# Neighbourhood convolution and self-attention on 8 cores: who turns the feature stacks of the first block

## Chip, cores and metric

The kernel runs on all 8 cores of one Trainium2 chip. Each core takes 4 of the 32 images, and the cores exchange nothing. The metric is the device time of the slowest core in microseconds, as the median of several runs.

## The reference

x has the shape (32, 56, 56, 64). First a depthwise 3x3 convolution whose centre tap is zero is added to x; then self-attention over the 3136 positions of each image is added, scaled by gamma:

```
y = x + depthwise3x3(x, kernel with its centre tap set to 0)
f = y @ kernel_f ; g = y @ kernel_g ; h = y @ kernel_h      # 64 -> 8, 8, 64 channels
beta = softmax(g f^T) over the 3136 keys
out = gamma * (beta @ h) + y
```

## The kernel before

A core holds 4 images as 2 pairs, one image of a pair in partitions 0 to 63, the other in 64 to 127. The positions of a pair are cut into 7 chunks of 448 (8 image rows); over both pairs there are 14 blocks a of queries. The keys of a block are taken in 25 units m: 24 tiles of 128 keys and one of the last 64 (p_left). The index u = 25a + m counts units.

**One unit.** TensorE makes the scores S^T (keys x 448 queries, L605) from fg, ScalarE turns them into p by an exponential (L797), and TensorE multiplies p with h (weighted, L648). Scores run three units ahead. VectorE adds up the p tiles for the denominators (L1068 in block 0, L1104 later), from block 1 on GpSimd takes a part of them. Two banks hold scores, so scores(u) wait for exp(u - 2).

**Features.** For each chunk B the convolution gives y (TensorE for chunks 1 and 2, VectorE for 0 and 3, GpSimd for the others). features(B) (L519) multiplies y with the weights. ScalarE copies h out (keep_values, L867). VectorE's split(B) (L980 to L1007) splits f and g into three bfloat16 parts each and places them as a stack: 128 positions x (4 tiles x 2 images) x 64 columns, one for f (k = 0) and one for g (k = 1). The semaphore stacked counts 2 for each chunk. To be used by the scores, a stack must be turned, so that its columns lie on partitions; it then stands in fg.

**Who turns.** The chunks of the first pair (B = 0 to 6) are turned by TensorE: transpose_stack (L360) makes 8 transposes into a bank of turn_ps, and ScalarE copies them to fg (keep_features, L846), which counts features_kept. For the last chunk it also copies the last 64 keys to f_left (L845). Chunks 7 to 13 are turned by SyncE: turn_features (L421) issues two transposing DMAs (L413, L417) for k = 0 and two for k = 1, and features_sent counts 16 for each when it has landed. features_ready (L336) says which of the two semaphores holds for a chunk. Queries of blocks 0 and 1 are turned once more by TensorE, after their shift is set; those of later blocks by SyncE (turn_queries).

**The order in block 0.** All queues are written out by hand. TensorE (L742 to L756), for c = 2 to 6: two units (not for c = 2), a wait for features_kept of c, turn_features(c), features(c + 1), then units as long as their scores need no chunk beyond c - 1. Scores of unit 7 are the first that need chunk 2, those of unit 10 chunk 3, of 14 chunk 4, of 17 chunk 5, of 21 chunk 6. From unit 18 on the units go in pairs (L672), both scores first. ScalarE (L907 to L923) puts keep_features(c) one unit after the last exponential that needs no chunk beyond c - 1. VectorE (L1192 to L1197) does the splits of chunks 2 to 6 after the sums of units 3, 6, 8, 11 and 15. SyncE's queue holds the loads, then for each block the hops of the denominators, the transposing DMAs and the store.

Of the kernel before, what the change touches and what calls it, by code (L numbers as in the profile page):

```python
# [39 lines left out]
BLOCKS = 7  # L40
# [32 lines left out]
TURNED_FIRST = 2  # L73
STACKS = BLOCKS
# [224 lines left out]
def after(eng, sem, count):  # L299

    if count > 0:
        eng.wait_ge(sem, count)
# [33 lines left out]
def features_ready(s, B):  # L336


    if B < BLOCKS:
        return s["features_kept"], B + 1  # L340
    return s["features_sent"], 16 * 2 * 2 * (B - BLOCKS + 1)
# [23 lines left out]
def attention(nc, mem, ins, out, first):  # L365


    with ExitStack() as ctx:
# [24 lines left out]
        def _(sp):  # L393
# [65 lines left out]

            for a in range(ALL):  # L460
# [29 lines left out]
        def _(pe):  # L490
# [118 lines left out]
            def weighted(u):  # L609
# [5 lines left out]
                if m == 0 and a:  # L615

                    after(pe, s["o_copied"], a if in_quarters(a) else a - 1)
                    if first:
                        pe.wait_ge(s["queries_kept"], TURNED_FIRST)
                        pe.wait_ge(s["features_kept"], BLOCKS)  # L620
                        pe.wait_ge(s["max_read"], a + 1)
                    if a == 1 and first:
                        pe.wait_ge(s["h_kept"], BLOCKS)
# [61 lines left out]
            def beside(u):  # L685
# [4 lines left out]
                if (a, m) == (0, FIRST_SAMPLE) and Q is not None:  # L690
                    pe.wait_ge(s["features_kept"], BLOCKS)
# [16 lines left out]
            if first:  # L708
# [34 lines left out]
                for c in range(2, BLOCKS):  # L743
# [6 lines left out]
                    pe.wait_ge(s["features_kept"], c)  # L750
                    turn_features(c, mem.prep_of(0))
# [25 lines left out]
        def _(act):  # L777
# [54 lines left out]
            def keep_features(B, bank):  # L832
# [5 lines left out]
                if c == 0:  # L838
                    if B == 0:
                        act.wait_ge(s["zeroed"], 2)  # L840
                    for rows, cols in halves(SAMPLE):
                        act.copy(mem.f_sample[rows, q, cols], turned[rows, 0:SAMPLE]).then_inc(s["sample_kept"], 1)
                elif c == BLOCKS - 1:
                    for rows, cols in halves(LEFT):
                        act.copy(mem.f_left[rows, q, cols], turned[rows, BP - LEFT:BP]).then_inc(s["left_kept"], 1)  # L845
# [31 lines left out]
            if first:  # L877
# [29 lines left out]
                for c in range(1, BLOCKS):  # L907
                    turn_at = {1: 2, 2: tiles_until(1)}.get(c, done + 1)
                    values_at = {1: 0, 2: tiles_until(1)}.get(c, done + 2)
                    while done < tiles_until(c - 1):  # L910
# [8 lines left out]
                        if done == turn_at:  # L919
                            keep_features(c, mem.prep_of(0))  # L920
# [3 lines left out]
            for u in range(done, total_units):  # L924
# [4 lines left out]
                elif step_at(a, "keep_values", m):  # L929
                    keep_values(prepared_in(a), mem.prep_of(a))  # L930
                elif first and (a, m) == (2, 20):
# [22 lines left out]
        def _(dve):  # L954
# [15 lines left out]
            def split(B, made, steps):  # L970
# [12 lines left out]
                if 0 in steps:  # L983
# [4 lines left out]
                    after(dve, s["turned"], min(B - STACKS + 1, BLOCKS))  # L988
                    if B >= STACKS:
                        dve.wait_ge(s["g_turned"], min(B - STACKS + 1, TURNED_FIRST))  # L990
# [440 lines left out]
```

## Time and profile before

| what | value |
|---|---|
| median of 3 runs | 453.47 us (453.18 to 454.3) |
| the profiled execution, its own time | 453.16 us |
| its span, slowest core (core 3) | 451.4 us |
| spans of the eight cores | 448.4 to 451.4 us |
| mean granted TensorE clock of the cores | 0.980 to 0.989 |
| busy: TensorE, VectorE, ScalarE, GpSimd | 94%, 84%, 79%, 73% |

Times in the profile are counted from the start of the span of core 3. PE is TensorE (PEld its loads of weights), DVE VectorE, ACT ScalarE, POOL GpSimd, SP or SPq SyncE and its queue. L648 is line 648 of the kernel. The granted clock is a share of full speed: 1.00 is 2.4 GHz, 0.50 is 1.2 GHz. In the lists in order of time, the brackets hold the idle time before an instruction and what ended it.

### The profile page before, as it was taken

How to read it: one execution, taken by the hardware profiler on the slowest of the kernel's cores; microseconds unless marked ns; L12 is line 12 of the kernel's file. 1: busy time of each engine (PE TensorE's matmuls, PEld its weight loads, DVE VectorE, ACT ScalarE, POOL GpSimd, SP SyncE). 2: the span in 40 equal slices, each digit the busy share in tenths (PEclk: the TensorE clock that was granted, in tenths of full speed). 3: DMA queues.
4: the chain of work that ended last, by engine and by line, in shares of the span. 5: the costliest groups of instructions: out<-in, count | busy, mean ns of one | idle time of the engine just before them, and what ended most of it. 6: DMA issues, size and time to landing. Idle time of an engine off the chain costs nothing.

```text
span 451.4 us, 9053 instructions; the slowest of 8 cores (448.4 to 451.4 us)
## 1 busy us (share of the span) xinstructions
PE 423.2 (94%) x3262; PEld 160.1 (35%) x3262; DVE 380.2 (84%) x503; ACT 355.1 (79%) x469; POOL 329.3 (73%) x255
## 2 busy tenths in 40 slices
PE   7797899999999999999999999999999999999991
PEld 3443343332333323333233233343434434343340
DVE  6756787999998899997999988699797979799983
ACT  4866377778786777777777777799999989999982
POOL 4888994398894997958979535176686767777872
PEclk9989699999999999999999999999999999999996
DMA  7300000002011021110211101101011111002010
GB/s 186 138 2 1 0 1 0 5 10 64 5 46 31 1 55 23 33 43 3 50 28 29 44 14 44 25 9 47 5 32 26 32 26 34 24 4 53 5 37 31
DMA packets 35410, 14.09 MB, mean 31 GB/s; under 512 B 30624, under 2 KB 35104, under 8 KB 35232
## 3 DMA queue, kind: packets, MB, share of 16 engines
q1 hardware_dynamic: 35360, 13.46, 12.3%
q8 instruction: 27, 0.44, 0.4%
q14 instruction: 23, 0.19, 0.2%
HBM read 6.92 MB, written 3.54 MB: 23 GB/s over the span
## 4 chain that ended last, share of the span: by engine, by line
PE 78%; DVE 7%; ACT 7%; issue 6%; DMA 1%; SPq 0%; DVEq 0%; ACTq 0%
PE turn_ps L648 29%; PE turn_ps L641 22%; PE s_ps L605 9%; PE s_ps L598 6%; ACT p L797 3%; DVE acc_ps L1104 3%; PE acc_ps L500 2%; PE turn_ps L519 2%; PE turn_ps L633 1%; PE turn_ps L500 1%; PE acc_ps L519 1%; ACT o L810 1%; DVE y L967 1%; PE turn_ps L629 1%; DMA x<-in_x 1%
## 5 line engine op out<-in xcount | busy, mean ns | idle before, releaser
L797 ACT ACTIVATE p<-s_ps 128x896 f32<-128x896 f32 x336 | 295.6, 918 | 54.8 <-PE s_ps L605 48.5
L1104 DVE TENSOR_TENSOR acc_ps<-acc_ps,p 128x896 f32<-128x896 f32 x202 | 221.9, 1099 | 17.8 <-ACT p L797 1.1
L648 PE MATMUL turn_ps<-p,h 128*64 128x448 f32 x768 | 169.9, 558 | 0.0
L1239 POOL TENSOR_TENSOR acc_pool<-acc_pool,p 128x896 f32<-128x896 f32 x57 | 122.1, 2142 | 30.2 <-ACT p L797 29.2
L641 PE MATMUL turn_ps<-p,h 64*64 64x448 f32 x1152 | 133.3, 536 | 5.1 <-ACT o L810 4.6
L1224 POOL TENSOR_TENSOR y<-y,tap_out 128x448 f32<-128x448 f32 x70 | 84.6, 1209 | 7.5 <-POOL y L1224 0.5
L1239 POOL TENSOR_TENSOR acc_pool<-p 128x896 f32<-128x896 f32 x13 | 29.0, 2228 | 64.7 <-ACT p L797 64.7
L648 PEld LDWEIGHTS turn_ps<-p,h 128*64 128x64 f32 x768 | 45.6, 136 | 71.5 <-issue 70.5
L605 PE MATMUL s_ps<-fg 51*128 51x448 bf16 x384 | 58.2, 357 | 3.2 <-ACT p L797 2.4
L641 PEld LDWEIGHTS turn_ps<-p,h 64*64 64x64 f32 x1152 | 42.7, 134 | 42.7 <-issue 26.4
L598 PE MATMUL s_ps<-fg 51*64 51x448 bf16 x576 | 55.7, 353 | 0.6
L1219 POOL TENSOR_SCALAR tap_out<-x,taps 128x448 f32<-128x448 f32 x56 | 41.8, 747 | 0.0
L605 PEld LDWEIGHTS s_ps<-fg 51*128 51x128 bf16 x384 | 14.8, 93 | 68.6 <-ACT p L797 35.2
L598 PEld LDWEIGHTS s_ps<-fg 51*64 51x64 bf16 x576 | 16.6, 104 | 42.4 <-ACT p L797 37.1
L1041 DVE TRANSPOSE_TENSOR_REDUCE den_part<-total 128x28 f32<-128x896 f32 x13 | 24.1, 1851 | 0.4
L1224 POOL TENSOR_TENSOR y<-x,tap_out 128x448 f32<-128x448 f32 x10 | 12.6, 1256 | 6.6 <-ACT tap_out L829 5.8
L829 ACT ACTIVATE tap_out<-x,taps 128x448 f32<-128x448 f32 x24 | 14.5, 661 | 3.4 <-DMA x<-in_x 3.4
L1261 POOL TENSOR_TENSOR out_block<-scaled,y 128x448 f32<-128x448 f32 x13 | 14.8, 1135 | 1.7
L1104 DVE TENSOR_TENSOR acc_ps<-p 128x896 f32<-128x896 f32 x13 | 15.8, 1218 | 0.0
L1014 DVE TENSOR_REDUCE smax<-acc_ps 128x8 f32<-128x512 f32 x5 | 3.5, 691 | 12.7 <-PE acc_ps L556 12.7
L1079 DVE TENSOR_TENSOR total<-acc_ps,acc_pool 128x896 f32<-128x896 f32 x12 | 13.1, 1092 | 1.2
L980 DVE CAST stack<-acc_ps 128x192 bf16<-128x192 f32 (+1 forms) x28 | 7.7, 316 | 7.1 <-ACT h L867 6.9
(116 smaller groups left out, 310.8 us busy)
## 6 DMA issues: line engine op xcount, KB each, us to landing
rden<-rden_hop SPq DMA_DIRECT2D x26, 112.0 KB, 2.9
out<-out_block SPq DMA_DIRECT2D x13, 224.0 KB, 2.2
x<-in_x SPq DMA_DIRECT2D x1, 1682.0 KB, 11.4
x<-in_x SPq DMA_DIRECT2D x6, 232.0 KB, 6.0
fg<-stack SPq DMA_TRANSPOSE x52, 2.3
den_terms<-left_hop SPq DMA_DIRECT2D x26, 3.5 KB, 2.2
x<-in_x SPq DMA_DIRECT2D x1, 290.0 KB, 2.9
out<-out_block SPq DMA_DIRECT2D x2, 112.0 KB, 1.7
```

What stands on the lines that cost most here:

```text
L598: mm = pe.matmul(mem.s_ps[KH * k:KH * k + KH, u % 2, i, 0:BP], mem.fg[rows, 0, col + KH * k:col + KH * k + KH], g[rows, :], start=True, st ...
L605: mm = pe.matmul(mem.s_ps[:, u % 2, i, 0:BP], mem.fg[rows, 0, col:col + KT], g[rows, :], start=True, stop=True)
L641: mm = pe.matmul(mem.turn_ps[ch, k, 0:BP], mem.h[keys, q, m, ch], mem.p[keys, (a * FULL + m) % SLOTS, i, :], start=(m == 0), stop=(k != i ...
L648: mm = pe.matmul(mem.o_of(a)[ch, 0:BP], mem.h[:, q, m, ch], mem.p[:, (a * FULL + m) % SLOTS, i, :], start=(m == 0), stop=False)
L797: act.activation(mem.p[:, n % SLOTS, :, :], mem.s_ps[:, u % 2, :, 0:BP], ACT.Exp)\
L829: act.activation(grid(mem.tap_out[:, n % TAP_SLOTS, :]), tap_view(mem, B, r, c), ACT.Copy, scale=mem.taps[:, 3 * r + c:3 * r + c + 1]).the ...
L1041: dve.tensor_reduce(mem.den_part[:, 0:2 * BP // SQUARE], squares(mem.total.rearrange("p i n -> p (i n)")), AX_X, ALU.add, apply_transpose= ...
L1104: dve.tensor_tensor(to, before, tile, ALU.add).then_inc(s["dve_sums"], 1)
L1219: pool.tensor_scalar(tap, tap_view(mem, B, r, c), mem.taps[:, 3 * r + c:3 * r + c + 1], 0.0, ALU.mult, ALU.add).then_inc(s["products"], 1)
L1224: pool.tensor_tensor(y, y if k else tap_view(mem, B, 1, 1), tap, ALU.add).then_inc(s["conv_pool"], 1)
L1239: pool.tensor_tensor(mem.acc_pool[:, :, :], before, tile, ALU.add).then_inc(s["pool_sums"], 1)
L1261: pool.tensor_tensor(mem.out_block[:, a % 2, :], mem.scaled[:, :], mem.y[:, block_cols(a)], ALU.add)\
```

## The change

Stacks of chunks 0 and 1 are still turned by TensorE. Those of chunks 2 to 6 are turned by SyncE's transposing DMAs: their turn_features stand in SyncE's queue ahead of the loop over the blocks, TensorE's transposes and the copies on ScalarE go, and the waits follow (features_sent now counts from chunk 2). The copies to f_left for chunk 6 are made by keep_ends after the exponential of unit 21. VectorE's split of a chunk of the second pair waits for the turns of the stack whose buffer it takes over.

```diff
--- before.py
+++ after.py
@@ -71,6 +71,8 @@
 HALF = BP // 2
 SLOTS = 10
 TURNED_FIRST = 2
+SENT_FROM = 2
+LEFT_AT = 21
 STACKS = BLOCKS
 PE_CONV = [1, 2]
 DVE_CONV = [0, 3]
@@ -336,9 +338,9 @@
 def features_ready(s, B):
 
 
-    if B < BLOCKS:
+    if B < SENT_FROM:
         return s["features_kept"], B + 1
-    return s["features_sent"], 16 * 2 * 2 * (B - BLOCKS + 1)
+    return s["features_sent"], 16 * 2 * 2 * (B - SENT_FROM + 1)
 
 
 def queries_ready(s, Q):
@@ -457,6 +459,9 @@
                     sp.dma_start(mem.rden[CH * i:CH * i + CH, :], mem.rden_hop[i:i + 1, :].to_broadcast([CH, BP]))\
                         .then_inc(s["rden_in"], 16)
 
+            if first:
+                for c in range(SENT_FROM, BLOCKS):
+                    turn_features(c)
             for a in range(ALL):
                 if a < LAST:
 
@@ -617,7 +622,7 @@
                     after(pe, s["o_copied"], a if in_quarters(a) else a - 1)
                     if first:
                         pe.wait_ge(s["queries_kept"], TURNED_FIRST)
-                        pe.wait_ge(s["features_kept"], BLOCKS)
+                        pe.wait_ge(s["features_kept"], SENT_FROM)
                         pe.wait_ge(s["max_read"], a + 1)
                     if a == 1 and first:
                         pe.wait_ge(s["h_kept"], BLOCKS)
@@ -688,7 +693,7 @@
                 bank = mem.prep_of(a)
 
                 if (a, m) == (0, FIRST_SAMPLE) and Q is not None:
-                    pe.wait_ge(s["features_kept"], BLOCKS)
+                    pe.wait_ge(s["features_kept"], SENT_FROM)
                     sample(Q, bank)
                 elif (a, m) == (0, FIRST_TURN) and Q is not None:
                     turn_queries(Q, bank)
@@ -747,8 +752,6 @@
                     while c > 2 and done < early + UNITS_AHEAD:
                         unit(done)
                         done += 1
-                    pe.wait_ge(s["features_kept"], c)
-                    turn_features(c, mem.prep_of(0))
                     if c + 1 < BLOCKS:
                         features(c + 1, mem.early_made(c + 1))
                     while done + 3 < tiles_until(c - 1):
@@ -840,9 +843,6 @@
                         act.wait_ge(s["zeroed"], 2)
                     for rows, cols in halves(SAMPLE):
                         act.copy(mem.f_sample[rows, q, cols], turned[rows, 0:SAMPLE]).then_inc(s["sample_kept"], 1)
-                elif c == BLOCKS - 1:
-                    for rows, cols in halves(LEFT):
-                        act.copy(mem.f_left[rows, q, cols], turned[rows, BP - LEFT:BP]).then_inc(s["left_kept"], 1)
                 act.copy(mem.fg[:, :, block_cols(B)], turned[:, 0:2 * BP].rearrange("p (k n) -> p k n", k=2))\
                     .then_inc(s["features_kept"], 1)
 
@@ -916,7 +916,7 @@
                             keep_y(1)
                         elif done == 5:
                             keep_values(2, mem.early_made(2))
-                        if done == turn_at:
+                        if done == turn_at and c < SENT_FROM:
                             keep_features(c, mem.prep_of(0))
                         if done == values_at and c + 1 < BLOCKS:
                             keep_values(c + 1, mem.early_made(c + 1))
@@ -928,6 +928,8 @@
                     keep_o(a - 1)
                 elif step_at(a, "keep_values", m):
                     keep_values(prepared_in(a), mem.prep_of(a))
+                elif first and (a, m) == (0, LEFT_AT):
+                    keep_ends(BLOCKS - 1)
                 elif first and (a, m) == (2, 20):
                     keep_ends(BLOCKS)
                 elif first and (a, m) == (BLOCKS, 20):
@@ -985,8 +987,9 @@
                     dve.wait_ge(s["h_kept"], B + 1)
                     if B == 0:
                         dve.wait_ge(s["stack_set"], 1)
-                    after(dve, s["turned"], min(B - STACKS + 1, BLOCKS))
                     if B >= STACKS:
+                        dve.wait_ge(s["turned"], min(B - STACKS + 1, SENT_FROM))
+                        dve.wait_ge(*features_ready(s, B - STACKS))
                         dve.wait_ge(s["g_turned"], min(B - STACKS + 1, TURNED_FIRST))
                         dve.wait_ge(*queries_ready(s, B - STACKS))
                         dve.memset(stack[:, 1, :, SHIFT0:KROWS], 0.0)
```

## Rows read from the trace of the kernel before

**Rows 1.** The page, chain that ended last, shares by engine.

```profile
PE 78%; DVE 7%; ACT 7%; issue 6%; DMA 1%; SPq 0%; DVEq 0%; ACTq 0%
```

**Rows 2.** Busy time of each engine, 84 to 252 us.

```profile
84.00:252.00 168.00, 166.46 (x929) 54.59 (x929) 153.99 (x211) 127.09 (x164) 142.79 (x127) 1.00 0.13 29
```

**Rows 3.** TensorE in order: start, duration, line, operation, idle before.

```profile
39.60 0.61 PE L360 MATMUL turn_ps<-ident_b,stack 128*128 128x128 bf16 x8 [1.50 <-DVE stack L1007]
40.05 1.18 PE L519 MATMUL acc_ps<-w,y 128*128 128x160 f32 x8
41.15 0.97 PE L648 MATMUL turn_ps<-p,h 128*64 128x448 f32 x4
42.06 0.36 PE L605 MATMUL s_ps<-fg 51*128 51x448 bf16 x2
...
43.25 0.66 PE L531 MATMUL s_ps<-w,y 128*128 128x64 f32 x4
...
47.23 1.06 PE L360 MATMUL turn_ps<-ident_b,stack 128*128 128x128 bf16 x8 [3.03 <-DVE stack L1007]
48.22 2.23 PE L519 MATMUL acc_ps<-w,y 128*128 128x160 f32 x8
```

**Rows 4.** Chain pieces (start, us), then TensorE in order.

```profile
55.88 0.55 PE turn_ps L360 x8
...
62.82 0.81 PE turn_ps L360 x8
...
68.66 0.58 PE turn_ps L360 x8
...
54.26 0.43 PE L605 MATMUL s_ps<-fg 51*128 51x448 bf16 x2
...
71.60 0.36 PE L605 MATMUL s_ps<-fg 51*128 51x448 bf16 x2 [0.27 <-ACT p L797]
...
72.41 0.36 PE L605 MATMUL s_ps<-fg 51*128 51x448 bf16 x2
```

**Rows 5.** TensorE: two windows of core 3, one of core 2; core 0's gap.

```profile
47.60:54.20 6.60, 6.60 (x23) 0.50 0.00 0
...
72.40:80.50 8.10, 8.09 (x45) 1.00 0.01 2
...
45.00:53.00 8.00, 7.86 (x44) 0.79 0.01 2
...
45.73 1.24 PE L360 MATMUL turn_ps<-ident_b,stack 128*128 128x128 bf16 x8 [2.39 <-DVE stack L1007]
```

**Rows 6.** ScalarE in order of time.

```profile
48.33 0.91 ACT L846 COPY fg<-turn_ps 128x896 bf16<-128x896 bf16 x1 [4.95 <-PE turn_ps L360]
...
75.06 1.73 ACT L797 ACTIVATE p<-s_ps 128x896 f32<-128x896 f32 x2 [1.18 <-PE s_ps L605]
```

**Rows 7.** SyncE's queue in order; landing of transposing DMAs.

```profile
82.36 0.33 SPq L436 DMA_DIRECT2D left_hop<-den_part  x1
...
100.92 1.30 SPq L413 DMA_TRANSPOSE fg<-stack  x1
...
104.76 1.20 SPq L417 DMA_TRANSPOSE fg<-stack  x1
...
DMA to landing us min/median/max: 2.3/2.3/4.2
```

**Rows 8.** VectorE in order of time.

```profile
39.10 0.35 DVE L1007 TENSOR_TENSOR stack<-acc_ps,stack 128x64 bf16<-128x64 f32 x2
...
46.73 0.35 DVE L1007 TENSOR_TENSOR stack<-acc_ps,stack 128x64 bf16<-128x64 f32 x2
...
59.41 0.61 DVE L980 CAST stack<-acc_ps 128x192 bf16<-128x192 f32 x2
...
61.25 1.08 DVE L1068 TENSOR_TENSOR acc_even<-acc_even,p 128x896 f32<-128x896 f32 x1
...
65.56 1.08 DVE L1068 TENSOR_TENSOR acc_odd<-acc_odd,p 128x896 f32<-128x896 f32 x1
```

## Prediction

> **What bounds the kernel now.** I began with the page and its chain of work that ended last, by engine: TensorE carries 78% of it [rows 1]. The busy time of the stretch from 84 to 252 us [rows 2] says how firm that is: TensorE works 166.46 of 168 us, so from 84 us on almost nothing can be hidden behind it. A delay of TensorE in block 0 should therefore arrive nearly whole at the end. VectorE is at 153.99 of the same 168 us, hence there is also little room for a gain.
>
> The change lies in block 0, so I read TensorE's instructions in order there, with the idle time before each. Stack 2 is turned at 39.60, after 1.50 us of idling for VectorE's L1007, and stack 3 at 47.23 after 3.03 us [rows 3]. Nothing else idles for long: from 47.23 to 72.41 there is one gap of 0.27 us [rows 4]. The reader is to see that the two gaps are waits for a stack to be filled, which the change doesn't speed up, and that after 47.23 TensorE works without a stop. Clock: after the gap of 3.03 us the granted clock was 0.50 (1.2 GHz) from 47.60 to 54.20 [rows 5]. The same features at L519 took 2.23 us there and 1.18 at the full clock of 40.05 [rows 3]. Core 0, whose gap was only 2.39 us, lost the clock too, and over 45 to 53 us all eight cores show a lowered one (of the eight rows the highest stands, core 2's with 0.79) [rows 5].
>
> **What is removed.** Of TensorE, the 40 transposes of stacks 2 to 6. Stack 3 costs 1.0 us (47.23 to 48.22), and in the chain stacks 4, 5 and 6 cost 0.55, 0.81 and 0.58; stack 2's 0.45 (39.60 to 40.05) lies between a wait and the features [rows 3, 4]. On the path that is 2.9 us. Of ScalarE, five copies of 0.91 us and the wait in front of each: the copy of stack 3 starts at 48.33 after 4.95 us of waiting, and holds up the exponential behind it [rows 6]. The two f_left copies, of 64x64 each, only move behind exp(21), into a gap of 1.18 us ahead of exp(22) [rows 6]. They write a fourteenth of what such a copy of 0.91 us writes, so the gap covers them: nothing. Without that cover they would cost at most what two of the big ones do, 1.8 us. The waits on features_kept in weighted and beside are for a count long reached; nothing.
>
> **What is added.** Twenty transposing DMAs on SyncE, four for a stack. SyncE's queue holds only the input loads before that point and its next work is at 82.36 us [rows 7], so nothing queues behind them. The price is the delay from a full stack to a readable one. The rows of the same four DMAs for stack 7 and later: the first takes 1.30 us of SyncE to issue, the fourth starts 3.84 us after the first, and each lands 2.3 us after its issue began [rows 7]. So 3.84 + 2.3 = 6.14, with the semaphores 6.2 us. Before, it was 2.6 us (full at 39.45, scores(7) at 42.06 [rows 3, 8]). The bounds are 2.6 us, as with TensorE (if all four could go like plain ones, rival A), and 8.0 us (the longest landing of such a DMA, 4.2, in place of 2.3 [rows 7]). I take 6.2, since the queue is empty in this stretch.
>
> **A rule against the row.** A plain DMA takes SyncE 0.33 us to issue, a transposing one 1.3 [rows 7]. The Trainium skill (Advanced Engine Details and Errata, X-Bar Transpose (TRN2)) says that transposing DMAs are as fast as regular ones. By that alone the fourth would start 1.0 us after the first and all would have landed after about 3.3 us, which is rival A. Here the row contradicts it as far as the issue goes, and the issue is what counts.
>
> **Putting it in order (core 3, clock of the profile).** A unit costs TensorE 0.90 us for the product with h and 0.29 for the next scores; features 1.1; the extra products 0.59 [rows 3, 4].
> - Up to 38.1 nothing changes. features(3) no longer stands behind stack 2 and starts at 38.1, not 40.05; weighted(4) ends at 40.1. scores(7) needs chunk 2: 39.45 + 6.2 = 45.7. TensorE idles 5.6 us, against 1.5 + 3.0 before, and surely comes back at the low clock.
> - Stack 3 is filled at 47.08 [rows 8], behind sums 4 to 6 that depend on nothing that changes. So it is full at that time as before, and readable at 53.3.
> - From 45.7: weighted(5), extra, scores(8), features(4), weighted(6), scores(9), weighted(7). At the full clock 0.9 + 0.6 + 0.3 + 1.1 + 0.9 + 0.3 + 0.9 = 5.0, at the low one 10. If the clock is back some 7 us after TensorE resumed, as before (47.23 to 54.2 [rows 3, 5]), scores(10) ends near 54.2; if it is back after half of that, at 53.6, held by stack 3. Before it ended at 54.7. I take 0.5 us early.
> - Stack 4: features(4) is kept about 52, so the split ends near 53.9 and the chunk is readable at 60.1; scores(14) is due at 60.5. No wait.
> - Stack 5: VectorE's split began at 59.41, right behind sum 11 [rows 8], and that was late because ScalarE did exp(11) behind the copy of stack 4. Now scores(11) ends 55.4, exp 56.3 (0.87 us each [rows 6]), sum 57.5 (1.1), split (1.84 us, 59.41 to 61.25 [rows 8]) 59.5, readable 65.7; TensorE is there at 65.4.
> - Stack 6 stands behind four sums that took VectorE 5.3 us (61.25 to 66.56 [rows 8]) and its own split: 59.5 + 5.3 + 1.9 = 66.7, readable 72.9. TensorE has all it can do without it (scores(20), sample(1)) finished at about 70.0. **It idles 2.9 us, and scores(21) starts at 72.9 instead of 72.41.** All the turning time that was saved is given back here: +0.5 us.
> - A gap of 2.9 us lies between those of 2.39 and 3.03 after which the clock fell on the cores read. From 72.40 to 80.50 TensorE had no gap before (8.09 of 8.10 us busy [rows 5]); at half clock each us of this loses half a us. The low stretch was 6.6 us on core 3 (3.3 us lost); on the fastest cores, at 0.79 over 8 us, it was 8 x 0.21 x 2 = 3.4 us (1.7 us lost) [rows 5]. Middle: +2.5 us.
> - Against it, the 1.5 us which TensorE doesn't work between 84 and 252 [rows 2] can soak up a part: -0.5.
>
> Sum: +0.5 + 2.5 - 0.5 = +2.5 us. The profiled execution took 453.16 us (span 451.4), 0.3 below the median of 453.47, so I forecast 455.8 us.
>
> **Rivals.**
> A, faster: stack 6 is readable early enough. The point is 70.0 us: for this a stack would have to be turned in 3.3 us, not 6.2. Then stack 3 is readable at 50.4, scores(10) ends some 4 us early, the later stacks come as fast as VectorE fills them (its four sums and the splits back to back), and scores(21) starts near 68: 4.4 us early, less what VectorE's load (153.99 of 168 us, 92%) takes back, about 449.5 us. For: all 2.9 us of turning are on the chain, ScalarE is freed. Against: the issue rows, which bind SyncE for 5 us a stack.
> B, no change: everything as above, but the 2.9 us gap doesn't cost the clock: +0.5, 453.7 us, or somewhat less if VectorE's four sums, 5.3 us before but 1.08 each at their quickest [rows 8], go quickly. For: after the gap of 1.50 us the features ran at full speed, 1.18 us [rows 3]. Against: behind the gap near 45 us all eight cores lost it.
> C, worse: both low stretches are of the long kind and the first outlasts the one of before (scores(10) at 55.4, +0.7): +0.9 +0.7 + 3.3 = 458 us.
>
> **Numbers.** Forecast with its neighbours above 454.8: 0.60, C 0.06, B 0.23, A 0.11. The range is 452.6 to 458.4: it leaves out A and the slowest tail. About 0.3% (1.4 us) is what a measurement of this kernel can tell from no change. Faster 0.11; same 0.24; slower 0.65.
>
> **What the profile after would show.** Twenty DMA_TRANSPOSE on SyncE between 39.5 and 72, a stack 5 us; no L360 rows for stacks 2 to 6; scores(7) near 45.7 after some 5.6 us of idling for a DMA; the same at chunk 6, near 72.9 after 2 to 3 us; clock 0.50 behind both; block 0's first 38 us unchanged. I am wrong if four transposes land in clearly less than 6 us, if VectorE fills stack 6 before 64 us, or if the clock stays at 1.00 behind the second gap.

## The result, and the profile after

The kernel with the change takes 461.25 us (median of 4 runs, 459.07 to 462.21) against 453.42 us (4 runs, 453.18 to 454.3): a ratio of 1.0166, 95% interval 1.0129 to 1.0204. The profiled execution took 460.4 us, its slowest span (core 5) is 457.6 us. The forecast was 455.8 us with 458.4 as its upper end: the sign was right, the size was too small by 5.4 us. In some executions one die runs at a lower granted clock (one of e5_waits_only took 522.53 us so, against a median of 455.95), and all times are medians without these.

The page of core 5 shows where to look. First the chain that ended last by engine, then the line of the scores, then the DMA issues (their number and the median us to landing).

```profile
PE 72%; DVE 8%; ACT 7%; issue 6%; SPq 3%; DMA 3%; DVEq 0%; ACTq 0%
...
L610 PE MATMUL s_ps<-fg 51*128 51x448 bf16 x384 | 58.9, 361 | 13.0 <-DMA fg<-stack 10.1
...
fg<-stack SPq DMA_TRANSPOSE x72, 2.4
```

TensorE's share of the chain fell from 78% [rows 1] to 72%, and SyncE's queue and the DMAs, 1% together before, now carry 6%. The scores wait 13.0 us in all, 10.1 of them for turned stacks. That is the part that was foreseen.

**Block 0.** TensorE in order of time, core 3 (start, duration, idle time before in brackets), against [rows 3, 4]:

```profile
38.04 0.97 PE L653 MATMUL turn_ps<-p,h 128*64 128x448 f32 x4
45.41 0.55 PE L610 MATMUL s_ps<-fg 51*128 51x448 bf16 x2 [6.39 <-DMA fg<-stack]
45.89 1.76 PE L653 MATMUL turn_ps<-p,h 128*64 128x448 f32 x4
...
51.28 1.76 PE L653 MATMUL turn_ps<-p,h 128*64 128x448 f32 x4
...
66.81 0.36 PE L610 MATMUL s_ps<-fg 51*128 51x448 bf16 x2 [1.01 <-DMA fg<-stack]
...
70.70 0.40 PE L561 MATMUL turn_ps<-f_sample,fg 128*128 128x128 bf16 x4
74.37 0.55 PE L610 MATMUL s_ps<-fg 51*128 51x448 bf16 x2 [3.27 <-DMA fg<-stack]
74.85 3.25 PE L653 MATMUL turn_ps<-p,h 128*64 128x448 f32 x8
```

Three gaps end on a landing: ahead of scores(7), scores(17) and scores(21). On the eight cores they are 5.75 to 6.39, 1.01 to 2.47 and 1.84 to 3.27 us. Behind the first, a product with h takes 1.76 us instead of 0.97. The windows say the same of the clock (busy time of PE, PEld, DVE, ACT, POOL, then granted clock, DMA share, GB/s; the first is the stretch in which TensorE never stops):

```profile
45.40:53.00 7.60, 7.59 (x26) 3.86 (x26) 4.32 (x8) 2.47 (x4) 7.35 (x7) 0.50 0.15 30
...
54.00:74.00 20.00, 16.09 (x96) 6.45 (x94) 17.50 (x28) 11.67 (x16) 18.12 (x13) 0.99 0.17 35
74.00:82.00 8.00, 7.63 (x29) 2.10 (x29) 3.82 (x5) 3.16 (x6) 0.00 (x0) 0.61 0.00 0
```

From 45.4 to 53.0 the clock is at 0.50 (1.2 GHz) throughout, and behind the gap at 74.37 it is low again. All cores show a low stretch behind the first gap, seven of eight behind the last (core 2, with 1.95 us, kept 1.00 over 74 to 82 us, and also behind its gap of 2.47 us ahead of scores(17)).

SyncE's queue on core 3, the four DMAs of stack 2 and those of stack 6, against [rows 7]:

```profile
38.34 1.30 SPq L415 DMA_TRANSPOSE fg<-stack  x1
39.68 1.33 SPq L419 DMA_TRANSPOSE fg<-stack  x1
41.06 1.95 SPq L415 DMA_TRANSPOSE fg<-stack  x1
43.04 1.20 SPq L419 DMA_TRANSPOSE fg<-stack  x1
...
68.26 1.19 SPq L415 DMA_TRANSPOSE fg<-stack  x1
69.49 1.20 SPq L419 DMA_TRANSPOSE fg<-stack  x1
70.73 1.23 SPq L415 DMA_TRANSPOSE fg<-stack  x1
72.00 1.20 SPq L419 DMA_TRANSPOSE fg<-stack  x1
```

Stack 6: first issue 68.26, last 72.00, scores 74.37, so 6.1 us. Stack 2 took 7.1 us from the first issue, because one issue lasted 1.95.

VectorE between stack 5 and stack 6, core 3, against [rows 8], then GpSimd beside it:

```profile
60.07 2.02 DVE L1071 TENSOR_TENSOR acc_even<-acc_even,p 128x896 f32<-128x896 f32 x1
62.01 1.08 DVE L1071 TENSOR_TENSOR acc_odd<-acc_odd,p 128x896 f32<-128x896 f32 x1
63.02 1.44 DVE L1071 TENSOR_TENSOR acc_even<-acc_even,p 128x896 f32<-128x896 f32 x1
64.38 2.02 DVE L1071 TENSOR_TENSOR acc_odd<-acc_odd,p 128x896 f32<-128x896 f32 x1
...
67.88 0.35 DVE L1010 TENSOR_TENSOR stack<-acc_ps,stack 128x64 bf16<-128x64 f32 x2
...
60.01 1.14 POOL L1227 TENSOR_TENSOR y<-y,tap_out 128x448 f32<-128x448 f32 x1
61.12 2.40 POOL L1222 TENSOR_SCALAR tap_out<-x,taps 128x448 f32<-128x448 f32 x1
63.60 1.84 POOL L1227 TENSOR_TENSOR y<-y,tap_out 128x448 f32<-128x448 f32 x1
```

The four sums took 6.25 us (60.07 to 66.32) where 5.3 were forecast: two of them at 2.02 us, before it was one. Each of the three long ones ends 0.94 to 0.96 us after an operation of GpSimd has ended (62.09 after 61.15, 64.46 after 63.52, 66.40 after 65.44), which is nearly the length of such a sum alone.

**Where the blocks end.** The exponential of the last keys of a block marks its end. The table is worked out from the starts of ScalarE's exponentials on p_left (L791, after the change L794), in us; a block is the time from one mark to the next.

```
                      before                     after
                      block 0  block 2  span     block 0  block 2  span
core 0                76.2     30.3     450.8    80.6     30.3     454.9
core 3                77.2     29.9     451.4    81.9     30.3     455.8
core 5                75.9     30.1     450.9    79.7     33.8     457.6
core 6                75.8     30.3     451.0    80.2     33.8     457.5
core 7                75.7     30.3     450.8    81.4     32.2     457.3
mean of all eight     75.7     30.2              81.0     31.4
```

Block 0 ends 5.3 us later on average. All other blocks have their old length, within 0.4 us, but for block 2 on cores 5, 6 and 7, which are the three slowest. For the profiled executions: core 5 leaves block 0 2.5 us after core 3 of before (79.7 - 77.2), takes 3.7 more for the rest (377.9 against 374.2), and what lies outside the span is 2.8 instead of 1.8 us; together 7.2 = 460.4 - 453.16.

**Block 2, not foreseen.** VectorE and then GpSimd, core 5, around the first sums of block 2:

```profile
111.62 1.10 DVE L1107 TENSOR_TENSOR acc_ps<-acc_ps,p 128x896 f32<-128x896 f32 x1 [0.48 <-ACT p L800]
114.81 1.88 DVE L1044 TRANSPOSE_TENSOR_REDUCE den_part<-total 128x28 f32<-128x896 f32 x1
116.60 2.96 DVE L1107 TENSOR_TENSOR acc_ps<-p 128x896 f32<-128x896 f32 x1
...
116.53 2.08 POOL L1242 TENSOR_TENSOR acc_pool<-p 128x896 f32<-128x896 f32 x1 [2.14 <-ACT p L800]
```

Core 0 of the same execution, whose block 2 took 30.3 us:

```profile
117.46 1.07 DVE L1107 TENSOR_TENSOR acc_ps<-p 128x896 f32<-128x896 f32 x1
...
117.41 3.06 POOL L1242 TENSOR_TENSOR acc_pool<-p 128x896 f32<-128x896 f32 x1 [2.15 <-ACT p L800]
```

And core 4 of the kernel before, where the 0.46 us of idling stands elsewhere, in block 4:

```profile
112.48 1.09 DVE L1104 TENSOR_TENSOR acc_ps<-p 128x896 f32<-128x896 f32 x1
...
112.48 3.03 POOL L1239 TENSOR_TENSOR acc_pool<-p 128x896 f32<-128x896 f32 x1 [1.83 <-ACT p L797]
...
174.28 1.10 DVE L1104 TENSOR_TENSOR acc_ps<-acc_ps,p 128x896 f32<-128x896 f32 x1 [0.46 <-DVE acc_ps L1104]
```

The reader is to see a race. Two sums start almost together, one on VectorE, one on GpSimd. Where GpSimd is 0.07 us ahead (core 5), VectorE's takes 2.96 us instead of 1.07; where it is 0.05 ahead or level, VectorE's is quick and GpSimd's takes 3.0 instead of 2.1. The loser seems to wait for the other's end: on core 5 GpSimd's sum ends at 118.61 and VectorE's 0.95 us later, about the length that it has alone. The Trainium skill (SBUF — State Buffer, section SBUF: two separate sides) states such an exclusive lock on a port pair of the two, taken by the one that starts first, for a VectorE operation with two inputs in SBUF, as this one has (p and p), against one of GpSimd that reads SBUF. The rows agree, but for the few hundredths of a us by which GpSimd can be ahead in the trace when VectorE still wins. GpSimd losing costs little: block 2 takes 30.3 us then, and 29.9 on core 3 of before, where VectorE is 0.33 us ahead. VectorE losing delays the splits, and TensorE then stands still:

```profile
126.47 0.40 PE L561 MATMUL turn_ps<-f_sample,fg 128*128 128x128 bf16 x4 [2.21 <-DVE stack L1010]
```

On cores 5 and 6 the clock falls as well behind that gap (0.94 over 114 to 142 us, 1.00 on the other six). In the kernel before VectorE wins on all eight cores.

### The profile page after: what moved, and what is told of

It is laid out like the page before. It is cut to its first block, busy times and chain, and to the rows that moved or that the text cites. A ratio compares the mean times of both kernels' runs of the same rounds, so it can differ in the third digit from the quotient of the medians.

```text
span 457.5 us, 8995 instructions; the slowest of 8 cores (454.6 to 457.6 us)
## 1 busy us (share of the span) xinstructions
PE 423.5 (93%) x3222; PEld 158.3 (35%) x3222; DVE 382.6 (84%) x503; ACT 351.3 (77%) x464; POOL 329.6 (72%) x255
## 4 chain that ended last, share of the span: by engine, by line
PE 73%; DVE 10%; ACT 6%; issue 5%; SPq 2%; DMA 2%; DVEq 0%; ACTq 0%
PE turn_ps L653 27%; PE turn_ps L646 22%; PE s_ps L610 8%; PE s_ps L603 6%; DVE acc_ps L1107 5%; ACT p L800 3%; PE turn_ps L505 2%; PE acc_ps L505 1%; PE turn_ps L524 1%; PE turn_ps L638 1%; DVE acc_ps L1074 1%; PE acc_ps L524 1%; SPq L415 1%; ACT o L813 1%; DMA fg<-stack 1%
## 5 line engine op out<-in xcount | busy, mean ns | idle before, releaser
L653 PE MATMUL turn_ps<-p,h 128*64 128x448 f32 x768 | 172.6, 565 | 0.0
L1242 POOL TENSOR_TENSOR acc_pool<-acc_pool,p 128x896 f32<-128x896 f32 x57 | 122.1, 2142 | 30.9 <-ACT p L800 29.9
L1227 POOL TENSOR_TENSOR y<-y,tap_out 128x448 f32<-128x448 f32 x70 | 86.9, 1241 | 7.4 <-POOL y L1227 0.5
L1107 DVE TENSOR_TENSOR acc_ps<-p 128x896 f32<-128x896 f32 x13 | 17.7, 1363 | 0.0
L1227 POOL TENSOR_TENSOR y<-x,tap_out 128x448 f32<-128x448 f32 x10 | 10.9, 1090 | 7.3 <-ACT tap_out L832 6.4
```

What stands on the lines that cost most here:

```text
L653: mm = pe.matmul(mem.o_of(a)[ch, 0:BP], mem.h[:, q, m, ch], mem.p[:, (a * FULL + m) % SLOTS, i, :], start=(m == 0), stop=False)
L1107: dve.tensor_tensor(to, before, tile, ALU.add).then_inc(s["dve_sums"], 1)
L1227: pool.tensor_tensor(y, y if k else tap_view(mem, B, 1, 1), tap, ALU.add).then_inc(s["conv_pool"], 1)
L1242: pool.tensor_tensor(mem.acc_pool[:, :, :], before, tile, ALU.add).then_inc(s["pool_sums"], 1)
```

## The experiments

Theory 1 is block 0: waiting for the landing, plus the clock lost in the gaps. Rivals were that the 20 DMAs themselves disturb the other engines, and, from the first experiment on, theory 2: something else moves an idle time of VectorE ahead of the race in block 2. No kernel leaves out a part of the computation. Ratios and differences are against the kernel before on the same chip, each ratio with its 95% interval (it can differ from the quotient of the two medians by up to 0.0014); "block 0" is its end, mean of eight cores (75.7 before, 81.0 after). Where an expectation puts the 0.46 us of the kernel before in block 3, it is the one at 174 us, which by the table's count lies in block 4.

### The DMAs alone

e1_unused: the kernel before, still turned by TensorE, and the same 20 DMAs beside it, into columns that are overwritten later.

```diff
+            if first:
+                for c in range(2, BLOCKS):
+                    turn_unused(c)      # as turn_features, to block_cols(B + BLOCKS)
+                sp.wait_ge(s["unused_sent"], 64 * (BLOCKS - 2))
...
+                if first and B == 2:    # in VectorE's shift
+                    dve.wait_ge(s["unused_sent"], 64 * (BLOCKS - 2))
```

> The kernel before, with the same twenty transposing DMAs added on SyncE, into columns of fg that later blocks overwrite: TensorE still turns the stacks, nobody in block 0 waits for the DMAs. My theory (the time goes into waiting for the landing and into the clock behind the wait): within 0.7 us of the kernel before. Rival (the DMAs themselves slow VectorE, ScalarE or GpSimd at the memory): a large part of the +7.8 us, at least +3.

Measured 457.88 us, ratio 1.0086 (1.0069 to 1.0103). Block 0 ends at 75.5, as before: the DMAs disturb nothing there. But block 2 took 33.8 or 33.9 us on all eight cores, VectorE idles 0.48 us at the last sum of block 1 (107.91 on core 0) and then loses the race. The expectation missed, and the miss gave theory 2. The total of +4.2 us is in the range of the rival, but it doesn't lie where the DMAs run. The edit adds a wait to VectorE's program besides the DMAs, so e1 alone can't say which of the two moved the idle time; e5 and e13 can. Block 11 is also 0.4 to 1.8 us longer on six cores, as in the open point at the end.

### One part of the change at a time

The list SENT says which stacks SyncE turns; the others stay with TensorE and ScalarE. All the rest of the change is in.

```diff
-SENT_FROM = 2
+SENT = [2]                   # e2_only2; [6] in e3_only6; [3, 4, 5] in e4_only345; [] in e5_waits_only
+KEPT = [c for c in range(BLOCKS) if c not in SENT]
...
+                    if c in KEPT:
+                        pe.wait_ge(s["features_kept"], KEPT.index(c))
+                        turn_features(c, mem.prep_of(0))
```

> Only stack 2 is turned by SyncE. Theory: the gap of some 6 us ahead of scores(7) comes, TensorE resumes some 3.6 us later than before at the low clock and takes over the turn of stack 3 late: +1.5 to +3.5 us; the later gaps stay away. Rival (the first gap is free, because VectorE's sums hold stack 3 anyway): within 0.7 us.

Measured 458.89, ratio 1.0113 (1.0096 to 1.013): +5.2 us, more than the +3.5 expected. Block 0 ends at 78.2 (+2.5). The gap ahead of scores(7) is 5.5 to 6.2 us, the wait for stack 3 is gone, none for a DMA comes later. Block 2 is 33.8 us on cores 1 to 3, which theory 1 didn't include.

> Only stack 6 is turned by SyncE. Theory: scores(21) wait until some 6.2 us after the stack is full, 2 to 3 us of idling near 72 us, and the clock falls on most cores: +3.5 to +5.5 us. Rival (waiting alone counts, not the clock): about +2 us.

Measured 460.24, ratio 1.0146 (1.0116 to 1.0176): +6.5 us, again more than expected (+5.5). Block 0 ends at 80.2 (+4.5), with 3.7 to 4.3 us of waiting ahead of scores(21) and the clock lost on all eight cores. One stack out of five brings most of block 0's loss: what precedes it on TensorE is back on time, and so the gap is longer than in the full change. Block 2 takes 32.2 us on three cores, among them core 2, the slowest.

> Stacks 3, 4 and 5 are turned by SyncE, 2 and 6 by TensorE. Theory: at 3 and 4 the landing lies beside other work, at 5 up to 1.5 us of waiting; three turns (2.4 us) leave the chain and the clock stays: -2 to 0 us. Rival (VectorE's sums, not TensorE, set when the stacks come): within 0.5 us of zero whatever is turned where.

Measured 457.22, ratio 1.0073 (1.0056 to 1.009): a miss, no gain. Block 0 ends at 76.3 (+0.6). The 3.03 us of waiting for stack 3 [rows 3] turned into one for its landing, here on core 1:

```profile
53.41 0.55 PE L611 MATMUL s_ps<-fg 51*128 51x448 bf16 x2 [5.90 <-DMA fg<-stack]
```

The 2.4 us of transposes that were saved went into the longer wait and its clock (0.84 over 38 to 60 us on all eight cores, which only three have in the kernel before). Block 2 took 32.2 or 33.7 us on six cores.

> No stack of block 0 is turned by SyncE: TensorE and ScalarE do all of it as before. What is left of the change are the other waits (VectorE waits for features_ready as well as for turned) and f_left copied after the exponential of unit 21. Theory 2 (a stall of some 0.5 us in VectorE's stream, which lies in block 3 of the kernel before and in block 1 of every changed kernel, makes VectorE lose a race against GpSimd at the start of block 2): block 0 as before, block 2 longer by 1.9 to 3.6 us on some or all cores, +1.5 to +4 us in all. Rival (block 2 is longer only because of the DMAs of block 0): within 0.7 us of the kernel before.

Measured 455.95 against 454.09, ratio 1.0043 (1.0027 to 1.0058). No stack is sent, block 0 ends at 75.4, and still 1.9 us are lost: block 2 takes 33.8 to 33.9 us on six cores. So this loss has nothing to do with who turns the stacks. It lies in the edits beside: the waits in VectorE's split, and the copies to f_left.

### Which edit moves VectorE's idle time

e13_vector_waits is the kernel before with one line: a wait more, met long before, in each of the seven splits of the second pair. e14_left_moved is the kernel before with nothing but the move of the f_left copies. e15_same_waits is the full change, with the split's waits merged so that there are three of them as before.

```diff
                     if B >= STACKS:
+                        dve.wait_ge(*features_ready(s, B - STACKS))      # e13
...
-                elif c == BLOCKS - 1:                                     # e14
-                    for rows, cols in halves(LEFT):
-                        act.copy(mem.f_left[rows, q, cols], turned[rows, BP - LEFT:BP]).then_inc(s["left_kept"], 1)
...
+                elif first and (a, m) == (0, 21):
+                    keep_ends(BLOCKS - 1)
...
-                        dve.wait_ge(*features_ready(s, B - STACKS))      # e15
-                        dve.wait_ge(s["g_turned"], min(B - STACKS + 1, TURNED_FIRST))
+                        if B - STACKS < 2:
+                            dve.wait_ge(s["g_turned"], B - STACKS + 1)
+                        else:
+                            dve.wait_ge(*features_ready(s, B - STACKS))
```

> The kernel before with one thing added: VectorE waits once more, for features_ready, ahead of each of the seven splits of the second pair; the count has long been reached, so the wait itself takes no time. Theory 2a (the place of VectorE's stall of 0.48 us depends on VectorE's own program): the stall lies in block 1 at the last sum on all cores, block 2 takes 32 to 34 us on most cores, as in e5_waits_only: +1.5 to +3.5 us. Rival 2b (moving f_left or another engine's program moved it): stall in block 3 as before, within 0.5 us.

Measured 456.27 against 453.87, ratio 1.0066 (1.0049 to 1.0083). Block 0 is unchanged (75.2). VectorE and GpSimd on core 1:

```profile
108.14 1.10 DVE L1105 TENSOR_TENSOR acc_ps<-acc_ps,p 128x896 f32<-128x896 f32 x1 [0.48 <-DVE acc_ps L1105]
...
113.13 2.80 DVE L1105 TENSOR_TENSOR acc_ps<-p 128x896 f32<-128x896 f32 x1
...
112.89 2.08 POOL L1240 TENSOR_TENSOR acc_pool<-p 128x896 f32<-128x896 f32 x1 [1.99 <-ACT p L797]
```

The idle time stands at the last sum of block 1, GpSimd is 0.24 us ahead, VectorE's sum takes 2.80 us, and block 2 lasts 32.2 to 33.9 us on all eight cores. Of the seven added waits only chunk 7's lies ahead of that sum, at 88 us, and it had long been met (block 0 ended at 75). So it isn't the waiting that costs, it is where the idle time falls.

> The kernel before with the two f_left copies of chunk 6 moved behind the exponential of unit 21, and nothing else. Theory 2a: the stall stays in block 3, block 2 at 30.3 us, within 0.5 us. Rival 2b: +1.5 to +3.5 us as in e5_waits_only.

Measured 453.01, ratio 0.9984 (0.9975 to 0.9993). The idle time stays at 174.24, block 2 at 29.9 or 30.3. Moving the copies costs nothing, as forecast; the 0.9 us by which it is faster are not explained (block 0 ends at 75.1 in its profiled execution, 0.6 earlier).

> The changed kernel with as many waits on VectorE as before (three ahead of a split of the second pair, where the count of one was reached anyway). Theory 2a: the stall is back in block 3, no block 2 over 30.4 us, block 0 still near 81 us: +5 to +6 us instead of +7.8. Rival 2b: the stall stays in block 1, +7 to +8.5 us.

Measured 459.5 against 453.87, ratio 1.0138 (1.0122 to 1.0153). The idle time is back in block 4, and VectorE is ahead in the race; core 1:

```profile
117.80 1.06 DVE L1113 TENSOR_TENSOR acc_ps<-p 128x896 f32<-128x896 f32 x1
179.57 1.10 DVE L1113 TENSOR_TENSOR acc_ps<-acc_ps,p 128x896 f32<-128x896 f32 x1 [0.46 <-DVE acc_ps L1113]
...
118.11 2.69 POOL L1248 TENSOR_TENSOR acc_pool<-p 128x896 f32<-128x896 f32 x1 [2.15 <-ACT p L804]
```

Block 2 takes 29.9 or 30.0 us on all eight cores, block 0 still ends at 81.0. The 5.6 us that stay are theory 1's, as far as block 0 shows it (+5.3).

The other way to end the race is to give GpSimd its first sum of block 2 one unit later (m = 6 instead of 5), in the full change (e6) and in the kernel before (e10).

```diff
+    if a == 2:
+        return [1, 6, 9, 13, 17]
     if a <= BLOCKS:
         return [1, 5, 9, 13, 17]
```

> The changed kernel, with GpSimd's first sum of block 2 taken from unit 6 instead of 5, so that it starts after VectorE's first sum. Theory 2: no core has a block 2 over 30.5 us, VectorE's first sum of block 2 takes 1.1 us everywhere, and the kernel stands at +4.5 to +5.5 us instead of +7.8. Rival (block 2 is longer for another reason): as the changed kernel, +7 to +8.5 us.

Measured 459.84 against 454.09, ratio 1.0129 (1.0099 to 1.016): +5.75 us, a little above the range expected. VectorE's idle time stays in block 1, but its sum takes at most 1.08 us and GpSimd's 2.09 to 2.11; block 2 is 30.6 or 30.7 everywhere.

> The kernel before with GpSimd's first sum of block 2 taken from unit 6. Theory 2: the kernel before won the race already, so nothing is gained; block 2 goes from 30.2 to some 30.6 us as in e6_pool_later: 0 to +0.5 us. Rival (the place of that sum is better anywhere): -0.5 us or more.

Measured 453.84, ratio 1.0008 (0.9999 to 1.0017): no change where there was no lost race.

### What the clock costs in block 0

Products whose result nobody reads fill TensorE's gaps, so that the clock has no gap to fall in: 12 ahead of scores(7) and 6 ahead of sample(1) in e8_filler, 7 and 3 in e9_filler_fit.

```diff
+            def fill(n, bank):
+                for _ in range(n):
+                    pe.matmul(bank[0:CH, 0:BP], mem.ones[:, :], mem.ones[:, 0:1].to_broadcast([128, BP]),
+                              start=True, stop=True)
...
+                if first and u == 4:
+                    fill(FILL_EARLY, mem.prep_of(0))
```

> The changed kernel, with 12 products of ones into an unused bank ahead of scores(7) and 6 ahead of sample(1), which TensorE does while it would wait; no other work. Theory 1 (the clock is a large part): scores(7) and scores(21) wait for the DMAs as before, but the clock stays at 1.00; block 0 ends at 76 to 78 us instead of 81.0. Rival (only the waiting costs): within 1 us of 81.0.

Measured 463.08, ratio 1.0197 (1.0164 to 1.0229). No low clock is left in block 0, but the products were sized wrongly: 12 of them (24 matmuls) took 9.23 us, longer than the gap. Block 0 ends at 81.3. It can't separate the two parts.

> As e8_filler, but 7 and 3 products instead of 12 and 6: each took 0.77 us there, so that they ended some 3 us and 1.5 us after the DMAs. Theory 1: now they fit in the gaps (5.4 and 2.3 us); the clock stays at 1.00 and block 0 ends at 77 to 79 us instead of 81.0. Rival (waiting alone counts): within 1 us of 81.0.

Measured 458.51 against 453.25, ratio 1.0103 (1.0088 to 1.0118). On core 5 the products fit, and the gap that is left is short:

```profile
39.73 5.45 PE L674 MATMUL turn_ps<-ones 128*64 128x448 f32 x14
46.36 0.36 PE L612 MATMUL s_ps<-fg 51*128 51x448 bf16 x2 [1.18 <-DMA fg<-stack]
```

Five cores have no low clock at all before 80 us, three a stretch of 3.4 us. Block 0 ends at 77.8. So the low clock costs the changed kernel 3.2 us of block 0 (81.0 - 77.8), a little more without those stretches. This is not a share of the 5.3 us by which it fell behind: the kernel before has a low stretch of its own near 45 us (granted clock over 38 to 60 us: 0.84 on three cores, 0.92 on five, against 0.77 on all eight after the change), and the filling takes away that part too. What the clock costs the kernel before no run shows, as none fills its gaps. Block 2 is lost on five cores, which is why the whole didn't gain as much as its block 0.

### Waiting for less

Scores of block 0 read as keys only f, the half that is turned first. In e7_keys_wait the two DMAs of k = 0 count on a semaphore of their own, keys_sent, and the scores wait for that one.

```diff
-                turn_stack(B, 0, s["features_sent"])
+                turn_stack(B, 0, s["keys_sent"])
                 turn_stack(B, 1, s["features_sent"])
...
-                        pe.wait_ge(*features_ready(s, q * BLOCKS + chunk_of(m)))
+                        pe.wait_ge(*keys_ready(s, q * BLOCKS + chunk_of(m)))
```

> The changed kernel, but the scores wait only for the two DMAs of the f half of a stack (counted by a semaphore of their own), not for all four. Theory 1 (the landing is the price): readable 3.7 us after full instead of 6.2, first gap some 3.3 us, the gaps ahead of scores(17) and scores(21) under 0.5 us, so no second loss of the clock; block 0 ends within 1.5 us of the kernel before (mean 75.7 us), 4 to 5 us ahead of the changed kernel. Rival (a queue or a contention that has nothing to do with the landing): block 0 within 1 us of the changed kernel's 81.0.

Measured 455.0 against 454.09, ratio 1.0026 (1.0005 to 1.0048). The first gap is 3.2 to 4.6 us, the last 1.2 to 2.3, and block 0 ends at 74.4: 6.6 us earlier than in the full change and 1.3 earlier than in the kernel before. That is more than was expected, although the last gap didn't go below 0.5 us. Block 2 takes it back on six cores (32.2 to 33.9 us).

That asked for the two remedies together: GpSimd's sum later (e11_keys_pool), five filling products in addition (e12_keys_pool_fill), and the merged waits instead (e16_keys_same). Their diffs are those above.

> The changed kernel with both repairs: scores wait for the f half only, and GpSimd's first sum of block 2 comes from unit 6. Theories 1 and 2 together: block 0 as in e7_keys_wait (mean 74.4 us, 1.3 below the kernel before), block 2 at 30.6 on all cores: -1 to -2 us against the kernel before. Rival (another stage takes the gain back): within 0.5 us of it.

Measured 453.98 against 453.25, ratio 1.0009 (0.9994 to 1.0023), where -1 to -2 us were expected. Block 0 ends at 74.1 and block 2 takes 30.7 us, but the slowest core doesn't gain. On core 2, block 11 took 29.9 us instead of 25.6, around a wait for the queries that a transposing DMA turns:

```profile
362.72 0.38 PE L617 MATMUL s_ps<-fg 51*64 51x448 bf16 x4 [2.72 <-DMA fg<-stack]
```

> As e11_keys_pool, with 5 products of ones ahead of scores(7) (3.9 us in the gap of some 4 us) to hold the clock. Theory 1: no clock at 0.50 between 42 and 52 us; TensorE reaches the later stacks earlier than VectorE fills them, so of the some 3.5 us that the clock costs only a part is got back: block 0 at 72.5 to 74 us, -2 to -3.5 us against the kernel before. Rival: no gain over e11_keys_pool, as the stacks set the time.

Measured 454.83, ratio 1.0039 (1.0023 to 1.0056). The low clock behind the first gap is gone, yet block 0 ends at 74.4, no earlier. Now the filling of the stacks sets the time, with gaps of 1.0 to 2.2 us ahead of scores(17) and 0.3 to 1.95 ahead of scores(21). On core 7, the slowest of this execution, the same race was lost one block earlier: GpSimd's first sum of block 1 is 0.14 us ahead of VectorE's, which takes 2.91 us, and block 1 takes 33.3 us instead of 29.1. In e4_only345 it happened on core 7 too (0.47 us ahead, 2.59 us, block 1 31.7 us). So the race isn't bound to block 2 or to the idle time: whatever shifts the two engines against each other can lose it.

> The changed kernel with the scores waiting for the f half alone (as e7_keys_wait) and three waits ahead of each of VectorE's splits. Theories 1 and 2a: block 0 near 74.3 us, block 2 at 30.3: mean of the cores 1 to 1.5 us under the kernel before; the time of the slowest core -0.5 to -1.5 us, less if single cores wait for a query's DMA in late blocks as in e11_keys_pool. Rival: within 0.5 us of the kernel before or slower.

Measured 453.73 against 453.87, ratio 0.9997 (0.9986 to 1.0007): the time of the kernel before. Block 0 ends at 75.3 in the mean (78.4 on core 2), block 2 takes 29.9 to 31.0, and single cores still lose 0.3 to 1.3 us in block 9. The slowest core's span is 0.6 us shorter than before (medians, 451.5 against 452.1), but the time outside the span is longer by as much (2.3 us in the mean against 1.8).

So no version that sends stacks beats the kernel before. Only e14_left_moved lies below it, by 0.16% (0.07% to 0.25%), and that one sends no stack.

## Why the prediction was wrong

The direction and the places of its losses in block 0 held. Two steps failed. One is the time of scores(21), where the delay was put at +0.5 us: it was 3.3 us in the mean of the cores. The other is VectorE's program, whose added waits weren't in the sum: they cost a race in block 2. This is the way of block 0, each row the mean of the eight cores in us:

```
                    before   after   later by
scores(10) start      52.2    54.0        1.8
scores(17) start      65.0    67.3        2.3
scores(21) start      70.9    74.2        3.3
end of block 0        75.7    81.0        5.3
```

Between the latest cores of the two kernels block 0 ends 4.7 us later (77.2 and 81.9). The times in the prediction's order came from core 3, and in the kernel before that was the latest core: its scores(21) stand at 72.41, the mean at 70.9, since its first low stretch was of the long kind, as on cores 0 and 7. After the change every core has a longer one still. So against core 3 the delay is smaller than against the other cores, but there too it was 2.0 us at scores(21). Point by point:

- **Nothing in block 0 is hidden behind TensorE** [rows 2]. It held: the blocks after 0 kept their lengths, apart from block 2, so block 0's delay arrived whole.
- **6.2 us from a full stack to a readable one.** It held: 6.1 us for stack 6 on core 3, up to 7.1 where an issue ran long. Most issues took 1.2 to 1.3 us, so rival A fell with it. By the section X-Bar Transpose (TRN2) of the Trainium skill's page Advanced Engine Details and Errata (transposing DMAs as fast as regular ones) it would have been an estimated 3.3 us; the trace doesn't bear that out for the issue on SyncE, 1.2 us here against 0.33 for a plain one [rows 7].
- **scores(7) after 5.6 us of idling, low clock behind; stack 3 full when it was.** It held: 5.75 to 6.39 us; stack 3 was full at 45.9 in the mean, 46.3 before.
- **"I take 0.5 us early" after the first low stretch, and 0.3 us of waiting at chunk 5.** It didn't hold. On core 3 scores(10) start at 54.17 (54.26 before), so nearly nothing was gained, and in the mean of the cores they come 1.8 us late. The clock was at 0.50 from 45.4 to 53.0, so these 7.6 us of work went at half speed. Stack 5 was full at 60.1 on core 3, not 59.5 (by the prediction's own terms, 57.5 + 1.84, it is 59.3), and its landing held scores(17) by 1.0 to 2.5 us.
- **Stack 6 filled at 66.7.** It was 68.2 on core 3: 0.6 us from stack 5, and 0.9 from the four sums, of which two ran at 2.02 us. These have two inputs in SBUF as well, GpSimd worked nearly all the time beside them (18.12 of 20 us over 54 to 74), and the long ones end a sum's length after one of its operations: the same blocking as in block 2, as far as the rows show it (no run takes GpSimd's work away there). In the mean stack 6 was full at 68.3, which is 1.0 us later than before (67.3) and not 1.8 earlier. So scores(21) started at 74.37 on core 3, 2.0 us later than in [rows 4], and 3.3 later in the mean, where the sum has +0.5. This is the term that was mis-sized most: the DMA's landing is added to the end of VectorE's chain, and I took that chain at the speed of one profile of one core.
- **A gap of 2.9 us there, and the clock lost.** It held, 1.84 to 3.27 us and seven of eight cores. So did about its price of +2.5: from scores(21) to the end of the block it was 4.8 us on every core before, and 4.8 to 7.6 us after, in the mean 2.0 more.
- **-0.5 for the slack** between 84 and 252 us. Hardly seen: block 1 takes 29.1 us on all cores, where it took 29.1 to 29.4. Block 4 takes 29.6 instead of 29.9, as the idle time of VectorE isn't in it any more.
- **Removed work and copies to f_left at nothing.** Held for the copies (e14). The waits of VectorE's split weren't in the sum at all, and there the second error lies: one already-met wait more per split moved an idle time of 0.48 us from block 4 to block 1, VectorE lost a race against GpSimd on up to eight cores, and the slowest core paid up to 3.6 us. By itself this costs 1.9 to 3.0 us (e5, e13). Inside the full change, where only three cores had lost, its removal brings 1.3 to 2.2 us: the loss against the kernel before on the same chip goes from 7.8 us to 5.75 (e6) and 5.6 (e15), the ratio from 1.0166 to 1.0129 and 1.0138.

Together: +5.3 us in block 0 (3.3 ahead of scores(21), 2.0 behind it) where +2.5 stood, 1.3 to 2.2 from block 2 where nothing stood, of 7.8 in all. The remaining 0.3 to 1.2 us aren't settled (0.6 more if block 0 is counted between the latest cores). A part is time outside the span: 1.6 to 2.8 us in the four executions, in the mean 2.3, against 1.8 in the kernel before. Rival C, both low stretches of the long kind at 458 us, was the nearest, and it had a chance of 0.06 only.

Two things stay open. What the idle time of 0.46 to 0.48 us is: it stands at the same instruction on all cores of a kernel and is always 0.46 to 0.48 us long; it was in block 1 in each kernel with a VectorE wait more than the kernel before, in block 4 in those without (before, e10, e14, e15, e16). No run shows the cause. And why single cores wait for a query's DMA in blocks 9 to 11: that is seen in the experiments above and on single cores of the full change only faintly (25.9 instead of 25.6 us).

## What to carry to other kernels

Price a transfer that replaces an engine's work by its delay from full to readable, issues included, and add it to the latest time at which the source can be full, not to a typical one. Read that on all cores: the core with the longest span may already have had the loss that the change brings to the others. If the transfer is on the path, first ask which part of the data the consumer needs (6.6 us here). A gap on TensorE is to be priced with the clock that may fall behind it (2.0 us of the 5.3 behind the last gap here), and its length alone doesn't tell whether it falls. And after any edit, waits that are always met among them, compare the lengths of all blocks on all cores: a shift of less than half a microsecond decided which of two engines ran its sum at full speed.

## What the runs showed of the hardware that was not expected

- Two sums of 128x896 f32 that start together on VectorE and GpSimd don't share the delay, one bears it whole, and the changeover is sharp. In the first sums of block 2, over all cores of the kernels here, VectorE's took 1.05 to 1.10 us when GpSimd started at most 0.05 us ahead of it, and 2.60 to 2.98 us when GpSimd was ahead by 0.09 or more (up to 0.45). From 0.06 to 0.08 both occur: 0.08 ahead, VectorE won on core 0 of e2_only2 and lost on its core 1. GpSimd's took 2.67 to 3.09 when it lost from 0.34 us behind to 0.08 ahead, 2.08 or 2.09 when it won.
- VectorE idles 0.46 to 0.48 us once at a fixed instruction, on all eight cores, and one already-met wait more in each of its splits moved that place from 174 to 108 us (e13), though only one of these waits stands ahead of it.
- The clock behind short gaps isn't decided by the gap's length alone: in e9_filler_fit a gap of 1.50 us on core 0 was followed by 0.50, one of 1.55 us on core 2 by 1.00; in the full change gaps of 1.95 and 2.47 us (core 2) by 1.00 and one of 1.84 us (core 5) by 0.50.
- 24 matmuls of 448 columns in f32, 64 rows of output each, took 9.23 us at the full clock, 0.38 us each (e8_filler, core 5).
